# Graph attention on one core: the softmax of a duo of graphs moved into one slot, with new orders on VectorE, ScalarE, GpSimd and SyncE

## The edit

The order of masked scores changes: those of graph 0, with their maxima, come at the end of the slot in which TensorE makes the scores, those of graph 1 first in the next. Exponentials, normalised and probabilities of both graphs then all lie in slot t + 1. VectorE's, ScalarE's and GpSimd's lists are put in another order; `factors` moves to the end of GpSimd's slot, in the slot of its statistics. SyncE loads x of a duo with one DMA, and sends both transposes of probabilities in slot t + 1, each behind a store. In the first slots `lower_h` comes one slot earlier, and `scales` directly behind `common_power`. In the last slots (t of 62 and more) scores come first on TensorE, and VectorE has a list of its own. Only moved lines whose place the lists below show are left out.

```diff
+ENDING = DUOS - 2
 # sync, slot
                     if static and t < FIRST:
-                        wait(sp, h_ready, t + LOAD - RING + 1)
+                        wait(sp, h_ready, u - RING + 1)
                     else:
-                        wait(sp, parts_lo, 2 * t - 3)
...
                         wait(sp, h_lo_ready, t + TURN + 1)
...
+                    sp.dma_start(x_in[:, r, :, :], x_rows[:, bass.ds(2 * u, 2), :]).then_inc(x_loaded[r], 16)
+                if valid(t - LATE):
+                    wait(sp, y_ready, 2 * (t - LATE) + 1)
+                    # store of graph 0, as before
...
 # transpose of h, as before
                     if not static or t >= FIRST:
-                        wait(sp, parts_lo, 2 * t - 2)
+                        wait(sp, parts_lo, 2 * t - 1)
                     sp.dma_start(x_res[:, k, :, :], ...
+                if valid(t - 1):
+                    # transpose of probabilities 0 into pt[:, (k - 1) % 2, 0]
+                if valid(t - LATE):
+                    wait(sp, y_ready, 2 * (t - LATE) + 2)
+                    # store of graph 1
+                if valid(t - 1):
+                    # transpose of probabilities 1 into pt[:, (k - 1) % 2, 1]
 # tensor, slot
+                if static and t >= ENDING:
+                    scores(0)
+                    scores(1)
                 qk_tile(0)
...
-                scores(0)
-                scores(1)
+                if not static or t < ENDING:
+                    scores(0)
+                    scores(1)
 # scalar, slot: list after the change (upper_probs now has u = t - 1 for both)
+                upper_context(); exponentials(0, 0); qk_upper(0); exponentials(0, 1); exponentials(1, 0)
+                qk_upper(1); exponentials(1, 1); v_upper(0); upper_probs(0); norm(0); qk_upper(2)
+                upper_probs(1); v_upper(1); norm(1); upper_h()
 # vector, weights: scales() at t == -4, behind common_power(), no longer at t == -3
 # vector, slot: list after the change (lower_probs now has u = t - 1 for both)
+                if static and t >= ENDING:
+                    if t == ENDING:
+                        masked_scores(1, t - 1); maxima(1, t - 1)
+                    lower_context(); reciprocals(0); residual(0); reciprocals(1); lower_v(0); lower_probs(0)
+                    lower_v(1); residual(1); masked_scores(0, t); maxima(0, t); lower_probs(1)
+                    masked_scores(1, t); maxima(1, t)
+                    return
+                masked_scores(1, t - 1); lower_context(); maxima(1, t - 1); qk_lower(0); reciprocals(0)
+                spread(); spread_done(); residual(0); mean_and_variance(); qk_lower(1); reciprocals(1)
+                lower_v(0); lower_probs(0); qk_lower(2); lower_probs(1); lower_v(1); residual(1)
+                masked_scores(0, t); maxima(0, t)
 # gpsimd, slot (factors: u, b = t + STATS, (k + STATS) % 2; normalised: u = t - 1 for both)
-                factors(); normalised(1); lower_h(); biased_x(); wait_for_mask(); normalised(0); mask_of()
+                if static and t < -1:
+                    lower_h(t + TURN + 1, (k + TURN + 1) % 2)
+                biased_x()
+                if not static or t >= 0:
+                    lower_h(t + TURN, (k + TURN) % 2)
+                wait_for_mask(); normalised(0); mask_of(); normalised(1); factors()
```

More of the change, by code:

```diff
@@ L204, in slot @@
                     if static and t < FIRST:
-                        wait(sp, h_ready, t + LOAD - RING + 1)
+                        wait(sp, h_ready, u - RING + 1)
                     else:
-                        wait(sp, parts_lo, 2 * t - 3)
[L208 to L220, removed]
-                        wait(sp, h_lo_ready, t + TURN + 1)
-                    sp.dma_start(x_in[:, r, 1, :], x_rows[:, bass.ds(2 * u + 1, 1), :].rearrange("n g f -> n (g f)")
-                                 ).then_inc(x_loaded[r], 16)
+                        wait(sp, h_lo_ready, t + TURN + 1)
+                    sp.dma_start(x_in[:, r, :, :], x_rows[:, bass.ds(2 * u, 2), :]).then_inc(x_loaded[r], 16)
+                if valid(t - LATE):
+                    wait(sp, y_ready, 2 * (t - LATE) + 1)
+                    sp.dma_start(out_rows[:, bass.ds(2 * (t - LATE), 1), :].rearrange("n g f -> n (g f)"), y[:, 0, :]
+                                 ).then_inc(stored[0], 16)
                 if valid(t + TURN):
@@ L460, in upper_probs @@
                 def upper_probs(i):
-                    u = t - (1, 2)[i]
+                    u = t - 1
                     if not valid(u):
@@ L490, in slot @@
                 upper_context()
+                exponentials(0, 0)
+                qk_upper(0)
+                exponentials(0, 1)
+                exponentials(1, 0)
+                qk_upper(1)
+                exponentials(1, 1)
+                v_upper(0)
+                upper_probs(0)
                 norm(0)
-                qk_upper(0)
+                qk_upper(2)
                 upper_probs(1)
[L494 to L499, removed]
                 v_upper(1)
-                upper_probs(0)
                 norm(1)
-                exponentials(1, 1)
                 upper_h()
@@ L573, in weights @@
                     common_power()
+                    scales()
                 if t == -3:
-                    scales()
                     low_weights("qk")
@@ L624, in masked_scores, with maxima @@
                         op0=ALU.mult, op1=ALU.add).then_inc(masked, 1)
-                def maxima(i):
-                    u = t - 1
+                def maxima(i, u):
                     if not valid(u):
@@ L638, in spread @@
                     r = (k + STATS) % RING
-                    wait(dve, x_loaded[r], 8 * (u - r) + 32)
+                    wait(dve, x_loaded[r], 4 * (u - r) + 16)
                     wait(dve, norm_ready, u - 1)
@@ L677, in lower_v @@
                        ALU.subtract).then_inc(v_ready, 1)
-                masked_scores(0)
+                if static and t >= ENDING:
+                    if t == ENDING:
+                        masked_scores(1, t - 1)
+                        maxima(1, t - 1)
+                    lower_context()
+                    reciprocals(0)
+                    residual(0)
+                    reciprocals(1)
+                    lower_v(0)
+                    lower_probs(0)
+                    lower_v(1)
+                    residual(1)
+                    masked_scores(0, t)
+                    maxima(0, t)
+                    lower_probs(1)
+                    masked_scores(1, t)
+                    maxima(1, t)
+                    return
+                masked_scores(1, t - 1)
                 lower_context()
-                maxima(0)
+                maxima(1, t - 1)
                 qk_lower(0)
-                lower_probs(1)
[L684 to L693, removed]
+                reciprocals(0)
+                spread()
+                spread_done()
+                residual(0)
+                mean_and_variance()
+                qk_lower(1)
+                reciprocals(1)
+                lower_v(0)
+                lower_probs(0)
+                qk_lower(2)
+                lower_probs(1)
                 lower_v(1)
                 residual(1)
-                lower_probs(0)
-                reciprocals(1)
+                masked_scores(0, t)
+                maxima(0, t)
             slots(dve, slot, weights)
@@ L722, in factors @@
                 def factors():
-                    u, b = t + NORM, (k + NORM) % 2
+                    u, b = t + STATS, (k + STATS) % 2
                     if not valid(u):
@@ L752, in mask_of, with lower_h @@
                                             ALU.mult, ALU.add).then_inc(mask_ready, 1)
[L754 to L755 removed]
+                def lower_h(u, b):
                     if not valid(u):
@@ L788, in slot @@
                 mask_of()
+                normalised(1)
+                factors()
             slots(pool, slot, weights)
```

23 lines of the change are left out of this document (9 added, 14 removed).

## The computation

```python
h = jnp.maximum(_layernorm(x), 0.0)
q, k, v = _heads(h @ Wq + bq), _heads(h @ Wk + bk), _heads(h @ Wv + bv)
scores = jnp.einsum('bhqd,bhkd->bhqk', q, k) / np.sqrt(64)
bias = jnp.where(adj, 0.0, -9e15)[:, None]
probs = jax.nn.softmax(scores + bias, axis=-1)
ctx = jnp.einsum('bhqk,bhkd->bhqd', probs, v)      # heads put side by side again
return x + ctx @ Wf + bf
```

## The kernel as it stood

| what | value |
|---|---|
| median of 3 runs | 1012.88 us (1012.28 to 1013.64) |
| the profiled execution: time, span of its core | 1016.84 us, 1015.0 us |
| PE, DVE, ACT, POOL busy | 932.3, 847.1, 758.2, 559.5 us |
| share of the span | 92%, 83%, 75%, 55% |
| mean granted clock of TensorE, of full speed | 0.988 |
| HBM read, written | 54.99 MB, 25.17 MB |

### One profiled run, no edit

The page is one execution under the profiler, slowest core; times in us unless marked ns, Lnnn a source line. Parts: engine busy times, 40 slices in busy tenths (PEclk is TensorE's granted clock), DMA queues, the critical chain, the costliest instruction groups (busy, mean ns, idle before and its releaser), DMA issues.

```text
span 1015.0 us, 25632 instructions
## 1 busy us (share of the span) xinstructions
PE 932.3 (92%) x8649; PEld 515.9 (51%) x8649; DVE 847.1 (83%) x1301; ACT 758.2 (75%) x2245; POOL 559.5 (55%) x587
## 2 busy tenths in 40 slices
PE   1999999999999999999999999999999999999965
PEld 0455555555554555555555555555455555555543
DVE  6588888888889889889888888888988988988773
ACT  4478778778778877877877877877787787787672
POOL 3466656655655655655665565565565565564441
PEclk9899999999999999999999999999999999999987
DMA  7457776667667667667776767767766766666553
GB/s 217 90 137 150 165 160 157 158 159 166 147 164 175 145 159 172 149 160 163 154 162 155 163 152 165 166 147 160 175 143 162 169 150 162 158 123 141 128 128 92
DMA packets 375199, 156.09 MB, mean 154 GB/s; under 512 B 324352, under 2 KB 375168, under 8 KB 375168
## 3 DMA queue, kind: packets, MB, share of 16 engines
q1 hardware_dynamic: 375168, 155.70, 67.3%
HBM read 54.99 MB, written 25.17 MB: 79 GB/s over the span
## 4 chain that ended last, share of the span: by engine, by line
issue 33%; DVE 28%; ACT 16%; PE 10%; POOL 9%; DMA 2%; POOLq 1%; DVEq 1%; ACTq 1%; SPq 0%
DVE parts L668 12%; POOL s L778 8%; DVE s L621 6%; ACT s L446 5%; DVE neg_max L631 5%; PE ps_qk L272 4%; ACT ct_hi L457 4%; PE ps_m L272 4%; ACT parts L466 4%; ACT h L476 4%; DVE q_lo L603 2%; DVE ct_lo L660 1%; DMA pt<-parts 1%; PE ps_m L380 1%; DMA w_raw_f<-in_L_gnn_Wf 1%
## 5 line engine op out<-in xcount | busy, mean ns | idle before, releaser
L778 POOL TENSOR_TENSOR s<-s,inv_sums 128x768 f32<-128x768 f32 x128 | 188.0, 1469 | 382.9 <-DVE inv_sums L612 382.9
L446 ACT ACTIVATE s<-s,neg_max 128x128 f32<-128x128 f32 x768 | 298.0, 389 | 69.9 <-DVE neg_max L631 68.4
L272 PE MATMUL ps_m<-w_hi_v,ht 128*128 128x384 f16 x768 | 208.7, 327 | 15.3 <-DVE y L592 15.3
L668 DVE TENSOR_TENSOR parts<-s,parts 128x768 f16<-128x768 f32 x128 | 187.0, 1461 | 21.4 <-ACT parts L466 21.4
L272 PE MATMUL ps_qk<-ht,w_hi_q 128*128 128x512 f16 x576 | 173.3, 383 | 5.5 <-DMA ht<-h_parts 4.2
L466 ACT ACTIVATE parts<-s 128x768 f16<-128x768 f32 x128 | 107.3, 838 | 93.0 <-POOL s L778 92.8
L272 PE MATMUL ps_qk<-ht,w_hi_k 128*128 128x512 f16 x576 | 172.2, 381 | 0.0
L272 PE MATMUL ps_m<-w_hi_f,ct_hi 128*128 128x384 f16 x384 | 128.2, 334 | 33.0 <-DVE v_lo L676 22.3
L446 ACT ACTIVATION_READ_ACCUMULATOR s<-s,neg_max 128x1 f32 x768 | 143.9, 187 | 0.0
L621 DVE SCALAR_TENSOR_TENSOR s<-ps_s,unscale,mask 128x768 f32<-128x768 f32 x128 | 130.2, 1017 | 15.8 <-issue 5.8
L272 PE MATMUL ps_m<-w_lo_f,ct_hi 128*128 128x384 f16 x384 | 127.5, 332 | 0.0
(11 more groups left out here) (77 smaller groups left out, 1652.6 us busy)
## 6 DMA issues: line engine op xcount, KB each, us to landing
x_in<-in_x SPq DMA_DIRECT2D x128, 192.0 KB, 2.6
x_res<-in_x SPq DMA_DIRECT2D x64, 384.0 KB, 3.7
out<-y SPq DMA_DIRECT2D x128, 192.0 KB, 2.6
adj_in<-in_adj SPq DMA_DIRECT2D x32, 64.0 KB, 2.1
pt<-parts SPq DMA_TRANSPOSE x128, 4.4
ht<-h_parts SPq DMA_TRANSPOSE x64, 3.9
w_raw_q<-in_L_gnn_Wq SPq DMA_DIRECT2D x1, 576.0 KB, 5.5
w_raw_k<-in_L_gnn_Wk SPq DMA_DIRECT2D x1, 576.0 KB, 6.6
```

The lines of the kernel that those rows point to most:

```text
L272: last = mm(psum, parts_a[a](i), parts_b[b](i), start=n == 0, stop=n == len(todo) - 1)
L446: last = activation(s[:, i, hd, :], s[:, i, hd, :], ACT.Exp, bias=neg_max[:, i, hd:hd + 1], accum_out=sums[:, i, hd:hd + 1])
L668: tt(parts[:, i, 1, :], s[:, i, :, :].rearrange("p h n -> p (h n)"), parts[:, i, 0, :], ALU.subtract).then_inc(parts_lo, 1)
L778: nc.gpsimd.tensor_tensor(s[:, i, :, :], s[:, i, :, :], inv_sums[:, i, :].unsqueeze(2).to_broadcast([128, HEADS, NODES]), ALU.mult).then_i ...
```

## Forecast, written ahead of the run

TensorE's own work was taken to bound the kernel at 14.02 us per slot: 1016.84 - 55.7 - 4.2 - 3 = 953.9 profiled, 950.2 at the median, 951 with imperfect hand-overs. The 80% range was 944 to 976.

## Measured

Faster: a run takes 5.6% less time than it did.

The changed kernel takes 956.94 us, the median of four runs (955.12 to 957.55); the kernel before, in the same session, 1013.19 (1012.28 to 1013.64). The ratio is 0.9443, with a 95% interval from 0.9427 to 0.9459: 5.6% faster, where 951 (6.1%) was forecast and the range was 944 to 976. The profiled run took 957.55, with a span of 955.7 us.

A forecast was written before the change was run, and what follows sets the result against it.

The forecast's parts named there:

- Steady slots: Slots 3 to 61: 59 slots fall from 882.88 us in all to 14.02 each, 55.7 us less.
- The walked starts: VectorE in one slot: forecast times of residual 0, values' low half, subtractions 0 and 1, and masked scores 0.
- the ring of the softmax: Chain from masked scores 0 to the next: 12.9 by starts, 13.64 by full durations, both below the slot's 14.02.
- the two stalls: TensorE's waits for VectorE in a steady slot: 0.40 before values 1 (for y), 0.58 before projection 1 (for v_lo).
- First slots: Start of the kernel: h ahead of the factors ends the first tile's wait; -4.2 us, bounds 0 and -6.
- Last slots: End of the kernel from 961.6: 48.3 us walked instead of 53.4; taken as -3, bounds -6 and +2.
- the step to the median: Whole time: the median of the runs lies 0.39% below the profiled run, so 953.9 becomes 950.2.
- the 0.8 allowed for hand-overs: Steady slots: a hand-over or two per slot not perfect, 0.015 us, 59 times, giving 951.
- Rival 1: Subtractions wait for GpSimd, probabilities come late for context 1: slots 14.9, 1004; partial 960 to 995; chance 0.18.
- one hit: A VectorE subtraction waiting in full for a GpSimd instruction, up to 2.1 us, 1.15 too much.
- Rival 2: GpSimd's ring through x_res's load, 10.7, binds beyond 14.02 with a 7.0 us load; 1035 at 8.5; chance 0.05.
- Rival 3: Stalls move one for one to context 1 and 0, and the ends gain nothing: about 1011; chance 0.03.

The follow-up runs named there:

- Experiments 5: Changed kernel with residual 0 moved behind the subtraction of graph 0's probabilities on VectorE: 1034.92 us, ratio 1.0193 to the kernel before.
- experiment 6: Changed kernel without the product of the high half with the weights' low half in values and projection (12 of 36 matmuls): 888.68 us, ratio 0.8756.
- Experiment 1: Kernel before with only VectorE's order changed, residual 0 and values' low half earlier, the softmax still across two slots: 1011.01 us, ratio 0.9968.
- experiment 4: Changed kernel with only GpSimd's order in the first slots undone, factors ahead of h again, scales still early: 963.94 us, ratio 0.9492.
- experiment 10: Changed kernel with TensorE's waits in slot 2 and slots 62 to 66 filled with unread 128-column products: 951.55 us, ratio 0.9375.
- experiment 2: Changed kernel with the separate order of the last slots taken out on TensorE and VectorE: 956.53 us, ratio 0.9428.
- Experiment 8: Changed kernel with GpSimd's addition to x_res moved behind normalised 1, so that it runs during VectorE's subtractions: 959.98 us, ratio 0.9450.
- experiment 7: Changed kernel with x_res loaded in two halves, graph 1's behind probability transpose 1 and residual 1: 1055.81 us, ratio 1.0413.

## Review

### Why the prediction was right, point by point

- **Steady slots.** Forecast 59 x 14.02 = 827.2; measured 828.31, of which 1.11 is slot 3's half clock. The walked starts (5.56, 7.5, 8.35, 10.4, 12.5) came within 0.1. Experiments 5 and 6 show both sides: a hand-over that is too late is paid in full, and the ring of the softmax is 12.9.
- **What held the old slot.** Here the reading was incomplete. It named the two stalls and VectorE's late order, and took the ring for a new cost that the change brings. Experiment 1 shows that a new order for VectorE alone, with y in good time, gives 0.3%, because the softmax across two slots closed in 14.9. The change pays because it also shortens that ring, to 12.9 (experiment 6). Which of its parts had to do so is open: the end of the straddle, x_res off the subtraction, or a reciprocal 0 that no longer stands behind the statistics. That the sum came out right owes something to luck: by this reading, a repair of the two stalls alone would also have been put at 14.02, and it gave 14.91.
- **First slots.** Forecast -4.2 (slot 3 at 74.4); measured 75.49, -3.2, and slot 3 then 1.1 longer. The cause (h behind the factors) held, by experiment 4, though that run loses more than the order itself, and the first tile came at 21.49 behind the bias product. Its first five matmuls, up to 23.40, still took about 0.8 longer than at the later pace, while the view gives a granted clock of 1.00 for them; why stays open. Two sizes were off: slot 0 started at 38.87 instead of 38, and masked scores stood at 48.82, 61.23 and 73.63, a ring of 12.4 where 13 was taken. And the half clock (0.50, at 75.49 to 77.60) after the 3.23 of waiting ahead of context 1 was not counted, though the prediction had counted the clock of the first tile.
- **Last slots.** Forecast -3, measured 51.9 instead of 53.4: -1.5. The prediction named TensorE's lower clock as a counterweight and took too little, but the clock is only a part. The steps walked as 10.0 (to masked scores 0 of duo 62), 9.7 (to those of duo 63), 11.7 (to the end of the last subtraction) and 16.9 (from there) took 11.6, 11.0, 13.8 and 15.5, and with full clock, in experiment 10, 9.9, 11.1, 12.1 and 14.5. So the first step was off by the clock alone, the third mostly. The second stays at 11 with full clock: the residual ahead of subtraction 0 comes 1.4 sooner, but the subtraction, put at 0.96, then falls into normalised 1 (920.51 to 921.98). Here it is in the changed kernel, and with filling:

```profile
925.05 0.92 DVE L666 TENSOR_TENSOR parts<-s,parts 128x768 f16<-128x768 f32 x1
```

```profile
920.60 2.19 DVE L678 TENSOR_TENSOR parts<-s,parts 128x768 f16<-128x768 f32 x1 [0.18 <-ACT parts L478]
```

  That the end with full clock (47.6) lies so near the 48.3 walked is luck: 1.8 too little in the second and third steps, 2.4 too much in the last, which had been read off the kernel before at a granted clock of 0.70 (998 to 1015). The separate order itself gave nothing (experiment 2).
- **From the profiled run to the median.** 953.9 was forecast for the profiled run and 957.55 measured: 1.0 and 1.1 in the first slots and slot 3, 1.5 in the last. The other 2.3 of the 5.9 between 951 and 956.94 come from the step to the median: 0.39% taken over from the kernel before, 0.06% found here, less the 0.8 allowed for hand-overs.
- **Rivals.** Rival 1 did not come: subtraction 0 waits 0.3 to 0.4 for normalised 1, subtraction 1 starts at 10.42, well short of 11.3. Experiment 8 forced one hit, and the slot stayed 14.02. Rival 2 is real with a later load (experiment 7) and far off without it: loads took 3.2 to 4.8 us. Rival 3, nothing to measure, is out.

### What to carry to other kernels

Before crediting a stall's repair with its time, close the ring that passes through the late instruction: if it is as long as the slot, moving that instruction only moves the wait. Then look at what stands in the ring without needing to, such as a reciprocal queued behind statistics. With one engine binding, a walk of the slot by starts gave every start to 0.1 us here, while in the last slots, where engines wait in turn, it missed a clash and the clock. Where TensorE idles ahead of dense work, as here for 3.23 us, look at the granted clock of what follows, and try filling the wait.

### What the runs showed of the hardware

- A wait of 3.23 us on TensorE, with other waits shortly before it, left the next slot at a mean granted clock of 0.92 (0.50 in its first 2 us) and cost 1.11 us there; with 50 small products in it the clock stayed 1.00. Over the last 50 us the clock was 0.83 without filling and 1.00 with it.
- GpSimd's instructions on two elements wait for VectorE as the large ones do: 1.21 and 1.37 us instead of 0.20 beside VectorE's low-weight instructions, and its own shown time includes the wait (2.53 instead of 1.82).
